# The end of a two-layer transformer kernel: one product moved ahead of two others on the matrix engine, and eleven additions moved behind the last splits and products on the vector engine

## The chip, the cores and the metric

The kernel runs on one core of a Trainium2 chip. The metric is the device time of one execution in microseconds (us), the median of three runs. Five engines work side by side, each through its own queue in the order in which its instructions were written: PE (TensorE, matrix products), DVE (VectorE, elementwise), ACT (ScalarE, functions and copies), POOL (GpSimd, elementwise and transfers with computed addresses) and SP (SyncE, plain transfers). They are tied together by semaphores only: an instruction that waits holds all that is behind it in its queue.

## The reference, cut to what matters

The input x has 4 batches of 512 tokens with 256 features. Two layers follow each other, and the change touches the end of the second:

```python
    xn = _layernorm(x, axis=-1)
    x = x + _L1_attn_ref(xn, ...) + _L1_ffn_ref(xn, ...)
    # _L1_attn_ref: u = xn W_in + b_in;  s_t = tanh(u_t + s_(t-1) * gamma + beta);  y = s W_out + b_out
    # _L1_ffn_ref:  8 routed experts, 2 of them for each token, and a shared expert (352 hidden units) for all tokens:
    #               y = sum_k share_k * expert_k(xn) + silu(xn Wg) * (xn Wu) Wd
```

So each output row is the residual row, plus the product of 512 recurrent states with W_out, plus two weighted rows of routed experts, plus a row of the shared expert.

## The kernel before, in words

**Blocks.** Time is cut into four blocks j = 0 to 3 of 128 steps; a block holds 128 x 4 tokens. The residual `xres` stays in on-chip memory, one 128 x 256 tile for each block and batch. All matrix products are made in three passes on fp16 halves: an operand is split into a rounded head and the rest, its tail.

**Units.** The second layer's experts are worked through in 36 units u = 0 to 35 (`UNITS`): three units of the shared expert for block 0, 24 that hold two routed tiles each, then three shared units (`"S", j, g`) for each of the blocks 1, 2 and 3. The end is made of units 33, 34 and 35, the three parts g = 0, 1, 2 of the shared expert for block 3. One shared unit runs through four engines: PE makes the gate and the up product (`shared_gate_up`, L967, by `split_product` at L704); ACT applies silu (L1237); DVE multiplies gate and up (`gated`, L1710, the instruction is L1719); ACT rounds the product to its head `hh` (`h_head`, L1248); POOL subtracts for the tail `hl` (`h_tail`, L1848); and two units later PE multiplies head and tail with the down weights (`shared_down`, L981, the instruction is L995, 12 matmuls of 256 columns), adding the three parts g up in one pair of accumulator banks: `Y[0]` for block 2, `Y[1]` for block 3.

**The states' product.** While the units run, DVE and ACT make the recurrence, one step each in turn (L1707 and L1278), six steps in a unit; the last step lies in unit 33. After it the 128 states of block 3 are split, in four parts c = 0 to 3 of 128 hidden values: ACT makes the heads (`split_states`, L1182), DVE the tails (L1618). `attend` (L796, the instruction is L811) then multiplies them with W_out in 48 matmuls of 256 columns. For block 3 it adds onto the same banks as the shared expert's down products (`onto`), so one addition on DVE takes up both sums.

**The additions on DVE.** `shared_add(j)` (L1631, the instruction is L1642) adds a block's banks onto `xres`, in two halves of two batches each. `combine(i)` (L1646, the instruction is L1654), called addition i below, adds the routed expert row that POOL has fetched with `gather(i)` (L1889, the instruction is L1898): i runs from 0 to 31, with i // 8 the block, i // 2 % 4 the batch and i % 2 which of the two experts. The additions 16 to 23 belong to block 2, 24 to 31 to block 3. Each waits for the one before it to be complete (L1650).

**What sets the order.** It is written out by hand in tables: `UNIT_FRONT` (what stands at the head of a unit, on each engine that has such a function), `GATHERS` and `COMBINES` (which gathers and additions go with which unit, at its end), and `COMBINED_BEFORE` (how many additions go ahead of each `shared_add`). For the end of the kernel before, this gives these queues:

- PE: unit 34: gate and up of g=1, then the down products of unit 32 (block 2, g=2). Unit 35: gate and up of g=2, then the down products of unit 33 (g=0). After the units (L1087 to L1090): the down products of units 34 and 35, then `attend` for block 3.
- DVE: unit 33: its product and additions 19 to 21. Unit 34: tails of states c=0 and 1, the unit's product, additions 22 to 24. Unit 35: `shared_add(2)`, tails c=2 and 3, the unit's product, additions 25 to 27. After the units: additions 28 to 31, `shared_add(3)`.
- ACT: unit 34: heads c=0 and 1, silu, head `hh` of unit 33. Unit 35: heads c=2 and 3, silu, head of unit 34. After the units: head of unit 35, which waits for the down products of unit 33, whose buffer it takes.
- POOL: unit 33: gathers 25 to 27. Unit 34: tail `hl` of unit 33, gathers 28 to 30. Unit 35: tail of unit 34, gather 31. After the units: tail of unit 35. Gather i waits until addition i-16 is done, since 16 row buffers go round.
- SP: for each block, when its additions and its `shared_add` are done, two transfers of 256 KB to the output, one for each half (L684).

Of the kernel before, what the change touches and what calls it, by code (L numbers as in the profile page):

```python
# [27 lines left out]
BATCH, SEQ, DIM = 4, 512, 256  # L28
KD = DIM // P
BLOCKS = SEQ // P  # L30
# [7 lines left out]
E1, K1, SHARED = 8, 2, 2  # L38
# [11 lines left out]
KH = HIDDEN // P  # L50
# [24 lines left out]
SHARED_ROWS = (120, 120, 112)  # L75
# [3 lines left out]
UNITS = ([("S", 0, g) for g in range(3)]  # L79
         + [("R", group, q) for group in (0, 1) for q in range(TILES // 2)]  # L80
         + [("S", j, g) for j in (1, 2, 3) for g in range(3)])
DENSE0 = BLOCKS * CH0
# [6 lines left out]
def build(nc, x, weights, consts, vectors, out):  # L89
# [10 lines left out]
    with ctx:  # L100
# [3 lines left out]
        def sem(name):  # L104
            return ctx.enter_context(nc.semaphore(name))
# [101 lines left out]
        def bank(name):  # L207
            return ctx.enter_context(nc.psum_tensor(name, [P, 512], f32))
# [4 lines left out]
        Y = [[bank("Y00"), bank("Y01")], [bank("Y10"), bank("Y11")]]  # L213
# [50 lines left out]
        down_done = sem("down_done")  # L264
# [34 lines left out]
        combined = sem("combined")  # L299
# [45 lines left out]
        def stages(phase):  # L345
# [56 lines left out]
            elif 1 < phase:  # L402
# [22 lines left out]
            26: [("attend", (2, Y[1]))],  # L425
            32: [("shared_add", (1, Y[1]))],
            34: [("split_states", (3, 0)), ("split_states", (3, 1))],
            35: [("shared_add", (2, Y[0])), ("split_states", (3, 2)), ("split_states", (3, 3))],
        }
        GATHERS = {**{18 + n: (2 * n, 2 * n + 2) for n in range(8)}, 30: (16, 19), 31: (19, 22), 32: (22, 25),  # L430
                   33: (25, 28), 34: (28, 31), 35: (31, 32)}
        COMBINES = {**{19 + n: (2 * n, 2 * n + 2) for n in range(8)}, 32: (16, 19), 33: (19, 22), 34: (22, 25),
                    35: (25, 28)}
        COMBINED_BEFORE = (0, 16, 25, 28)
        SORTER_MADE = 6
        UNIT_WOVEN = {3: ("norm", 3, 0, 2), 4: ("norm", 3, 12, 2), 7: ("route", 7, 0, 1), 8: ("route", 7, 6, 1),
                      9: ("place", 3, 0, 1), 10: ("place", 3, 6, 1), 11: ("table", 1, 0, 1), 12: ("table", 1, 6, 1)}
# [33 lines left out]
        def after(eng, semaphore, value):  # L471

            if not isinstance(value, int) or value > 0:
                eng.wait_ge(semaphore, value)

        def kind(n):

            return UNITS[n - DENSE0][0] if n >= DENSE0 else "D"

        def dense_units(n):  # L480

            return sum(1 for m in range(DENSE0, n) if kind(m) == "S") + min(n, DENSE0)
# [53 lines left out]
        def block_of_gather(i):  # L536

            return i // (K1 * BATCH), i // K1 % BATCH, i % K1
# [152 lines left out]
        def _(pe):  # L691
# [100 lines left out]
            def w_out(c, part):  # L792
                slot, off = (REC + c, HIDDEN) if c < 2 else (REC + 2, (c - 2) * DIM)
                return W[:, slot, part, off:off + DIM]

            def attend(j, pair):  # L796

                pe.wait_ge(states_out, KH * (j + 1))
                onto = j == BLOCKS - 1
                if j == 0:  # L800
                    pe.wait_ge(u_copied, KH * (BLOCKS - 1))
                elif j == 1:
                    pe.wait_ge(rank_read, BLOCKS)
                    pe.wait_ge(u_copied, KH * BLOCKS)
                elif j == 2:
                    pe.wait_ge(attended, 4)
                for b in range(BATCH):
                    n, bank_ = 0, pair[b // 2][:, b % 2 * DIM:(b % 2 + 1) * DIM]
                    for c in range(KH):
                        for sp_, wp in PRODUCTS:  # L810
                            last = nc.tensor.matmul(bank_, SH[:, sp_, BATCH * c + b, :], w_out(c, wp),  # L811
                                                    start=n == 0 and not onto, stop=n == 3 * KH - 1,
                                                    skip_group_check=True)
                            n += 1
                    if b % 2:
                        last.then_inc(attend_done, 1)
# [129 lines left out]
            def down(j, c, a, start=False, stop=False):  # L946
                pe.wait_ge(htail_done, j * CH0 + c + 1)
                act = (hh, hl)
                for dh in range(KD):
                    last = split_product(Y[j % 2][dh][:, :], [  # L950
                        (lambda p_: weight(CHUNK0 + c, p_, 2 * KD * P + dh * P), lambda p_: act[p_][:, a, :])],
                        start=start, stop=stop)
                last.then_inc(down_done, 1)
# [25 lines left out]
                product(U[a], KD).then_inc(up_done, 1)  # L979

            def shared_down(n, j, g):  # L981
                a, rows, stop = n % 2, SHARED_ROWS[g] + (g == 0), g == 2 and j < BLOCKS - 1
                pe.wait_ge(htail_done, dense_units(n + 1))
                if g == 0:
                    pe.wait_ge(pieces_split, SHARED_PIECE + 1)
                    pe.wait_ge(attended, 2 if j == 0 else 2 * (BLOCKS - 1))
                    if j == 2:
                        pe.wait_ge(tile_y, TILES)
                    elif j == BLOCKS - 1:
                        pe.wait_ge(shared_added, 4)  # L990
                act = (hh, hl)
                acc = Y[j % 2]
                for b in range(BATCH):
                    for m, (wp, ap) in enumerate(PRODUCTS):
                        last = nc.tensor.matmul(  # L995
                            acc[b // 2][:, b % 2 * DIM:(b % 2 + 1) * DIM], act[ap][0:rows, a, b * P:(b + 1) * P],
                            W[0:rows, SHARED_DOWN, wp, g * DIM:(g + 1) * DIM],
                            start=g == 0 and m == 0 and b % 2 == 0, stop=stop and m == 2, skip_group_check=True)
                last.then_inc(down_done, 1)
# [66 lines left out]
            def downs(n):  # L1066
                if n < DENSE0:
                    down(BLOCKS - 1, CH0 - 2 + n % 2, n % 2, stop=n % 2 == 1)
                elif kind(n) == "R":
                    tile_downs(n)  # L1070
                else:
                    shared_down(n, *UNITS[n - DENSE0][1:])

            for u, (what, at, part) in enumerate(UNITS):
                n = DENSE0 + u
# [9 lines left out]
                    tile_gate_up(n, 1)  # L1085
                downs(n - 2)
            n = DENSE0 + len(UNITS)  # L1087
            downs(n - 2)
            downs(n - 1)
            attend(BLOCKS - 1, Y[1])  # L1090


        @block.scalar
# [239 lines left out]
        def _(dve):  # L1333
# [288 lines left out]
            def attend(j, pair):  # L1622
                dve.wait_ge(x_added, 2 * (j + 1))
                for half in range(2):
                    dve.wait_ge(attend_done, 2 * j + half + 1)
                    rows = xres[:, j, 2 * half:2 * half + 2, :]
                    nc.vector.scalar_tensor_tensor(out=rows, in0=pair[half][:, :].rearrange("p (b d) -> p b d", b=2),
                                                   scalar=Y_DESCALE, in1=rows, op0=ALU.mult, op1=ALU.add)\
                      .then_inc(attended, 1)

            def shared_add(j, pair):  # L1631

                dve.wait_ge(attended, 2 if j == 0 else 2 * (BLOCKS - 1))
                after(dve, combined, COMBINED_BEFORE[j] if j < BLOCKS - 1 else K1 * BATCH * BLOCKS)
                dve.wait_ge(x_added, 2 * (j + 1))
                if j < BLOCKS - 1:
                    dve.wait_ge(down_done, dense_units(DENSE0 + UNITS.index(("S", j, 2)) + 1))
                for half in range(2):
                    if j == BLOCKS - 1:
                        dve.wait_ge(attend_done, 2 * j + half + 1)  # L1640
                    rows = xres[:, j, 2 * half:2 * half + 2, :]
                    nc.vector.scalar_tensor_tensor(out=rows, in0=pair[half][:, :].rearrange("p (b d) -> p b d", b=2),  # L1642
                                                   scalar=Y_DESCALE, in1=rows, op0=ALU.mult, op1=ALU.add)\
                      .then_inc(shared_added, 1)

            def combine(i):  # L1646

                j, b, k = block_of_gather(i)
                dve.wait_ge(yg_loaded[i % RING_YG], 16 * (i // RING_YG + 1))
                after(dve, combined, i)  # L1650
                dve.wait_ge(attended, 4 if j < 2 else 6)
                dve.wait_ge(shared_added, 2 if j < 2 else 4 if i < COMBINED_BEFORE[2] else 6)
                rows = xres[:, j, b, :]
                nc.vector.scalar_tensor_tensor(out=rows, in0=YG[:, i % RING_YG, :], scalar=share_of[:, j, k, b:b + 1],  # L1654
                                               in1=rows, op0=ALU.mult, op1=ALU.add).then_inc(combined, 1)
# [109 lines left out]
            for u in range(len(UNITS)):  # L1765
                n = DENSE0 + u
# [28 lines left out]
                unit_step(5)  # L1795
                for i in range(*COMBINES.get(u, (0, 0))):
                    combine(i)
            for i in range(COMBINED_BEFORE[3], K1 * BATCH * BLOCKS):
                combine(i)
            shared_add(BLOCKS - 1, Y[1])  # L1800

# [208 lines left out]
```

## Time and profile before

| what | value |
|---|---|
| median of three runs | 701.4 us (700.51, 701.4, 704.57) |
| the profiled execution: its own time | 703.51 us |
| the profiled execution: its span, first to last instruction | 701.8 us |
| PE busy | 632.3 us (90% of the span) |
| DVE busy | 485.5 us (69%) |
| ACT busy | 368.8 us (53%) |
| POOL busy | 254.3 us (36%) |
| mean granted clock of PE | 0.97 |

The span is what the trace covers; some 1.7 us of the execution lie outside it. A row's time is from the start of the span. Engine shares are averages over the whole kernel and say little on its last 25 us, to which the change belongs. The granted clock is 1.00 where PE runs at 2.4 GHz and 0.50 where it runs at 1.2 GHz.

### The profile page before, as it was taken

The numbers are of one execution on the slowest core, as the hardware profiler recorded it, in microseconds if no ns is written. First come the engines' busy times: TensorE is split into PE (matmuls) and PEld (weight loads), VectorE is DVE, ScalarE is ACT, GpSimd is POOL, SyncE is SP. The second block draws the span as 40 slices with busy tenths as digits, with TensorE's granted clock in tenths as the row PEclk, the third lists the DMA queues.
The fourth block names the chain that finished last, engine by engine and source line by source line (L and its number), as shares of the span: only waits on it lengthen the run. The fifth ranks groups of instructions, "written<-read, shape, count | busy, mean of one in ns | idle before, by whom it ended". The sixth has DMA issues, their size and how long they took to land.

```text
span 701.8 us, 12651 instructions
## 1 busy us (share of the span) xinstructions
PE 632.3 (90%) x3607; PEld 344.4 (49%) x3607; DVE 485.5 (69%) x1515; ACT 368.8 (53%) x1008; POOL 254.3 (36%) x267
## 2 busy tenths in 40 slices
PE   6999999999899988989999978999868899888976
PEld 2664444544444433444544433454454577566644
DVE  7965775667835777875787876667783656774685
ACT  3445455456446456467556555645456647563450
POOL 5246222222241235332134423123511352662582
PEclk8999999999999999999999999999997999999997
DMA  8105478753675238545445520507222254851132
GB/s 303 50 1 182 158 253 258 247 178 102 217 287 177 92 120 244 186 141 172 158 154 181 191 90 1 206 11 118 68 54 61 78 150 124 175 152 65 53 106 83
DMA packets 91228, 99.06 MB, mean 141 GB/s; under 512 B 30478, under 2 KB 81774, under 8 KB 90734
## 3 DMA queue, kind: packets, MB, share of 16 engines
q10 hardware_dynamic: 45840, 46.40, 20.3%
q1 hardware_dynamic: 39950, 37.21, 18.1%
q0 software_dynamic: 5376, 14.69, 7.0%
q8 instruction: 30, 0.49, 0.3%
q14 instruction: 32, 0.26, 0.1%
HBM read 27.96 MB, written 64.03 MB: 131 GB/s over the span
## 4 chain that ended last, share of the span: by engine, by line
PE 34%; DVE 21%; issue 17%; ACT 13%; POOL 6%; DMA 3%; POOLq 1%; ACTq 0%; DVEq 0%
PE Y L704 10%; DVE zbuf L1707 8%; PE G L704 6%; PE U L704 5%; ACT RING L1278 5%; PE U L1024 3%; PE Y L811 3%; POOL hl L1848 2%; PE Y L1059 2%; POOL W L1898 2%; ACT scr L1237 2%; ACT hh L1248 2%; DVE scr L1724 2%; DVE scr L1719 1%; DMA yrows<-scr 1%
## 5 line engine op out<-in xcount | busy, mean ns | idle before, releaser
L1848 POOL TENSOR_TENSOR hl<-scr,hh 128x512 f16<-128x512 f32 (+2 forms) x100 | 117.6, 1176 | 305.3 <-ACT hh L1248 303.8
L1707 DVE TENSOR_TENSOR_SCAN zbuf<-gam,RING 128x32 f32<-128x32 f32 x512 | 155.6, 304 | 90.8 <-ACT RING L1278 89.8
L1278 ACT ACTIVATE RING<-zbuf 128x16 f32<-128x16 f32 x512 | 111.0, 217 | 178.3 <-DVE zbuf L1707 172.6
L704 PE MATMUL G<-xT,W 128*128 128x512 f16 (+2 forms) x600 | 148.1, 384 | 10.6 <-ACT scr L1237 5.8
L704 PE MATMUL U<-xT,W 128*128 128x512 f16 (+2 forms) x600 | 147.7, 383 | 0.0
L704 PE MATMUL Y<-hh,W 128*128 128x512 f16 x352 | 119.7, 381 | 17.7 <-POOL hl L1848 17.4
L704 PEld LDWEIGHTS G<-xT,W 128*128 128x128 f16 (+3 forms) x600 | 59.9, 103 | 78.2 <-issue 13.1
L1719 DVE TENSOR_TENSOR scr<-scr,U 128x512 f32<-128x512 f32 (+2 forms) x100 | 67.4, 674 | 43.9 <-PE U L704 30.3
L704 PEld LDWEIGHTS U<-xT,W 128*128 128x128 f16 (+3 forms) x600 | 61.9, 103 | 69.7 <-issue 2.3
L1237 ACT ACTIVATE scr<-G 128x512 f32<-128x512 f32 (+2 forms) x100 | 58.7, 587 | 43.0 <-PE G L704 42.8
L1248 ACT ACTIVATE hh<-scr 128x512 f16<-128x512 f32 (+2 forms) x100 | 61.8, 618 | 31.8 <-DVE scr L1724 24.6
L704 PEld LDWEIGHTS Y<-hh,W 128*128 128x128 f16 (+1 forms) x352 | 34.4, 98 | 71.0 <-POOL hl L1848 24.7
L704 PE MATMUL Y<-hl,W 128*128 128x512 f16 x176 | 66.9, 380 | 0.0
L1724 DVE TENSOR_TENSOR scr<-scr,CS 128x512 f32<-128x512 f32 x88 | 62.7, 712 | 0.7
L1917 POOL DMA_DIRECT2D yrows<-scr x48 | 26.8, 559 | 68.2 <-issue 67.0
L1059 PE MATMUL Y<-W,hh 88*128 x192 | 33.9, 279 | 9.4 <-DVE hl L1737 8.8
L1884 POOL DMA_INDIRECT xrows<-XR,row_id x32 | 35.4, 1106 | 8.0 <-issue 7.5
L704 PE MATMUL Y<-xT,W 128*128 128x512 f16 x144 | 35.2, 396 | 1.9 <-DVE gexp L1420 1.9
L1898 POOL DMA_INDIRECT W<-yrows,row_id x32 | 33.4, 1044 | 8.9 <-issue 6.6
L1024 PE MATMUL U<-W,BD 128*128 x144 | 26.7, 325 | 6.3 <-DVE scr L1731 4.2
L1024 PE MATMUL U<-W,CS 128*128 x144 | 27.5, 330 | 4.5 <-DVE scr L1731 3.5
L1618 DVE SCALAR_TENSOR_TENSOR SH<-RING,SH 128x512 f16<-128x512 f32 (+1 forms) x16 | 17.0, 1086 | 15.6 <-ACT SH L1182 15.6
(198 smaller groups left out, 833.6 us busy)
## 6 DMA issues: line engine op xcount, KB each, us to landing
xrows<-zeros ACTq DMA_DIRECT2D x15, 1280.0 KB, 5.8
yrows<-zeros ACTq DMA_DIRECT2D x12, 1536.0 KB, 6.0
stage<-weights SPq DMA_DIRECT2D x20, 384.0 KB
yrows<-scr POOLq DMA_DIRECT2D x48, 128.0 KB
yrows<-zeros ACTq DMA_DIRECT2D x3, 1408.0 KB, 5.6
stage<-weights SPq DMA_DIRECT2D x14, 256.0 KB
parked<-RING SPq DMA_DIRECT2D x1, 3520.0 KB, 12.7
W<-parked SPq DMA_DIRECT2D x1, 3520.0 KB, 11.3
```

Of the source, the lines that this page charges most:

```text
L704: last = nc.tensor.matmul(bank_, w(wp), act(ap), start=start and n == 0, stop=stop and n == count - 1)
L1024: last = nc.tensor.matmul(U[t][:, 0:2 * FE], XG[r % RING_XG][:, t, xp * KD + kd, :], w[:, :, :, at:at + FE].rearrange("p o g n -> p (o g) n"),
L1059: last = nc.tensor.matmul(bank_[:, t * DIM:(t + 1) * DIM], act[ap][0:HF, a, at:at + P], routed_down[0:HF, half, wp, DS(experts[n][t], 1), ...
L1237: nc.scalar.activation(sg[a][rows, :], G[rows, :], ACT.Silu, scale=1.0 / W_SCALE).then_inc(silu_done, 1)
L1248: nc.scalar.activation(hh[rows, a, :], h32[a][rows, :], ACT.Copy).then_inc(hhead_done, 1)
L1278: nc.scalar.activation(RING[:, (t + 1) % RING_T, ::2], zbuf[:, 1::2], ACT.Tanh).then_inc(state_done, 1)
L1707: nc.vector.tensor_tensor_scan(zbuf[:, :], gam[:, :], RING[:, t % RING_T, :], 0.0, ALU.mult, ALU.add)\
L1719: nc.vector.tensor_tensor(h32[a][rows, :], sg[a][rows, :], U[a][rows, :], ALU.mult).then_inc(gated_done, 1)
L1724: nc.vector.tensor_tensor(h32[a], h32[a], spread_slot(phase), ALU.mult).then_inc(h_done, 1)
L1848: nc.gpsimd.tensor_tensor(hl[rows, a, :], h32[a][rows, :], hh[rows, a, :], ALU.subtract)\
L1884: nc.gpsimd.indirect_dma_start(xrows, bass.IndirectOffsetOnAxis(row_id[:, j, b, k:k + 1], 0), XR[:, b, :], None).then_inc(scattered, 16)
L1898: nc.gpsimd.indirect_dma_start(YG[:, i % RING_YG, :], None, yrows, bass.IndirectOffsetOnAxis(row_id[:, j, b, k:k + 1], 0))\
```

## The change

PE's queue has `attend` for block 3 ahead of the down products of units 34 and 35, and the mark of the end of the accumulation moves from `attend` to the last down product. On DVE, `shared_add(2)` moves from the head of unit 35 to behind the units, and with it the additions 22 to 27, which stood at the ends of units 34 and 35; the tails c=2 and 3 and the product of unit 35 move ahead of them. `shared_add(2)` now stands ahead of the additions 22 to 24 instead of behind them. `shared_add(3)` waits for the last down products as well as for `attend`. An addition of a token's first expert (even i) no longer waits for the addition before it. No instruction is added or taken out.

```diff
@@ UNIT_FRONT @@
-            35: [("shared_add", (2, Y[0])), ("split_states", (3, 2)), ("split_states", (3, 3))],
+            35: [("split_states", (3, 2)), ("split_states", (3, 3))],
@@
-        COMBINES = {**{19 + n: (2 * n, 2 * n + 2) for n in range(8)}, 32: (16, 19), 33: (19, 22), 34: (22, 25),
-                    35: (25, 28)}
-        COMBINED_BEFORE = (0, 16, 25, 28)
+        COMBINES = {**{19 + n: (2 * n, 2 * n + 2) for n in range(8)}, 32: (16, 19), 33: (19, 22)}
+        COMBINED_BEFORE = (0, 16, 22)
@@ PE, attend @@
-                                                    start=n == 0 and not onto, stop=n == 3 * KH - 1,
+                                                    start=n == 0 and not onto, stop=n == 3 * KH - 1 and not onto,
@@ PE, shared_down @@
-                a, rows, stop = n % 2, SHARED_ROWS[g] + (g == 0), g == 2 and j < BLOCKS - 1
+                a, rows, stop = n % 2, SHARED_ROWS[g] + (g == 0), g == 2
@@ PE, after the units @@
             n = DENSE0 + len(UNITS)
+            attend(BLOCKS - 1, Y[1])
             downs(n - 2)
             downs(n - 1)
-            attend(BLOCKS - 1, Y[1])
@@ DVE, shared_add @@
-                if j < BLOCKS - 1:
-                    dve.wait_ge(down_done, dense_units(DENSE0 + UNITS.index(("S", j, 2)) + 1))
+                dve.wait_ge(down_done, dense_units(DENSE0 + UNITS.index(("S", j, 2)) + 1))
@@ DVE, combine @@
-                after(dve, combined, i)
+                after(dve, combined, i if k else 0)
@@ DVE, after the units @@
-            for i in range(COMBINED_BEFORE[3], K1 * BATCH * BLOCKS):
+            shared_add(2, Y[0])
+            for i in range(COMBINED_BEFORE[2], K1 * BATCH * BLOCKS):
                 combine(i)
             shared_add(BLOCKS - 1, Y[1])
```

## Rows read from the trace of the kernel before

**Rows 1.** Chain that ended last: start us, us, what.
```profile
630.85 5.26 PE Y L811 x48
...
686.43 1.46 POOL W L1898
...
689.74 2.74 PE Y L995 x12
692.48 6.01 PE Y L811 x48
698.51 0.69 DVE xres L1642
```

**Rows 2.** Windows of 1 us: busy us of PE, PEld, DVE, ACT, POOL; then granted clock.
```profile
643.00:644.00 1.00, 1.00 (x4) 0.50 (x3) 0.00 (x0) 0.50 (x2) 0.41 (x1) 0.50 0.04 16
687.00:688.00 1.00, 1.00 (x8) 0.68 (x5) 1.00 (x3) 0.22 (x1) 0.89 (x1) 0.53 0.63 224
693.00:694.00 1.00, 1.00 (x7) 0.72 (x6) 0.00 (x0) 0.00 (x0) 0.00 (x0) 0.55 0.00 0
```

**Rows 3.** Timeline of PE: start us, duration us, instruction, [idle before it <- releaser].
```profile
641.67 0.61 PE L704 MATMUL G<-xT,W 128*120 128x512 f16 x2 [2.04 <-DVE hl L1737]
...
681.51 0.28 PE L995 MATMUL Y<-W,hh 121*128 121x256 f16 x1 [0.67 <-POOL hl L1848]
...
682.73 0.27 PE L995 MATMUL Y<-W,hh 121*128 121x256 f16 x1
...
686.33 0.28 PE L995 MATMUL Y<-W,hh 120*128 120x256 f16 x1 [3.33 <-POOL hl L1848]
```

**Rows 4.** Timeline of DVE, from the product of unit 34 to the last addition.
```profile
679.40 0.70 DVE L1719 TENSOR_TENSOR scr<-scr,U 120x512 f32<-120x512 f32 x1
679.99 1.75 DVE L1654 SCALAR_TENSOR_TENSOR xres<-W,share_of,xres 128x256 f32<-128x256 f32 x1
...
683.01 0.69 DVE L1642 SCALAR_TENSOR_TENSOR xres<-Y,xres 128x512 f32<-128x512 f32 x1
683.62 0.68 DVE L1642 SCALAR_TENSOR_TENSOR xres<-Y,xres 128x512 f32<-128x512 f32 x1
684.21 1.00 DVE L1618 SCALAR_TENSOR_TENSOR SH<-RING,SH 128x508 f16<-128x508 f32 x1
685.12 1.97 DVE L1618 SCALAR_TENSOR_TENSOR SH<-RING,SH 128x508 f16<-128x508 f32 x1
687.02 0.67 DVE L1719 TENSOR_TENSOR scr<-scr,U 112x512 f32<-112x512 f32 x1
...
688.18 0.48 DVE L1654 SCALAR_TENSOR_TENSOR xres<-W,share_of,xres 128x256 f32<-128x256 f32 x1
688.76 1.20 DVE L1654 SCALAR_TENSOR_TENSOR xres<-W,share_of,xres 128x256 f32<-128x256 f32 x1
690.05 0.48 DVE L1654 SCALAR_TENSOR_TENSOR xres<-W,share_of,xres 128x256 f32<-128x256 f32 x1
...
691.78 0.48 DVE L1654 SCALAR_TENSOR_TENSOR xres<-W,share_of,xres 128x256 f32<-128x256 f32 x1
```

**Rows 5.** Timeline of ACT: heads of the states c=2 and 3, and the last head.
```profile
677.54 2.07 ACT L1182 ACTIVATE SH<-RING 128x508 f16<-128x508 f32 x2
...
687.78 0.63 ACT L1248 ACTIVATE hh<-scr 112x512 f16<-112x512 f32 x1 [7.02 <-DVE scr L1719]
```

**Rows 6.** Timeline of POOL: the tails of units 33, 34 and 35.
```profile
680.29 1.17 POOL L1848 TENSOR_TENSOR hl<-scr,hh 120x512 f16<-120x512 f32 x1
...
685.10 1.17 POOL L1848 TENSOR_TENSOR hl<-scr,hh 120x512 f16<-120x512 f32 x1
...
688.49 1.19 POOL L1848 TENSOR_TENSOR hl<-scr,hh 112x512 f16<-112x512 f32 x1 [0.60 <-ACT hh L1248]
```

**Rows 7.** Transfers issued in 687:688, 676:694 and 699:702: count, KB, median us to landing.
```profile
W<-yrows,row_id POOLq DMA_INDIRECT x1, 3.2
...
out<-xres SPq DMA_DIRECT2D x2, 256.0 KB, 3.3
...
out<-xres SPq DMA_DIRECT2D x1, 256.0 KB, 2.1
```

## The prediction

> **What bounds the kernel now.** The change touches only the end, so I read the chain that ended last first. From 686.43 us it is short: the last gather on POOL, a tail on POOL, the down products of unit 35 (689.74), the 48 states' products right behind them (692.48 in the chain), and the second half of `shared_add(3)` at 698.51 [rows 1]. The reader is to see that the last 9 us are PE alone, with an addition and a transfer behind it, while DVE, ACT and POOL have finished: the last routed addition ends at 691.78 + 0.48 = 692.26 [rows 4].
>
> The second view is PE's timeline, for what PE did before that. It had nothing to do for 3.33 us ahead of 686.33, where the down products of unit 34 waited for POOL's tail [rows 3]. The windows show the second price of that idle time: from 687 on the granted clock is 0.53, so 1.2 GHz, and still 0.55 at 693 [rows 2]. The states' product therefore took 6.01 us of the chain, against 5.26 us for an equal one at 630.85 [rows 1].
>
> The third view is DVE's timeline: why could the states' product not fill the hole? Its last operand, the tail c=3, ends at 685.12 + 1.97 = 687.09 [rows 4], though ACT had the heads ready at 677.54 + 2.07 = 679.61 [rows 5]. Between lie three additions and both halves of `shared_add(2)`, from 679.99 to 684.30 [rows 4]. The product of unit 35 follows at 687.02, and ACT idles 7.02 us until it comes [rows 5].
>
> **The change, part by part.** The queues are the same up to the product of unit 34 at 679.40, so I start there.
>
> *Tails c=2 and 3.* They follow the product of unit 34 and begin at 679.99, where the first of the moved additions stood. An undisturbed one takes 1.00 us and the next begins 0.91 later (684.21, 685.12) [rows 4]. But POOL's tail of unit 33 runs from 680.29 to 681.46 [rows 6], and DVE instructions that meet such a tail are held: the addition at 679.99 took 1.75 and ended at 681.74, the one at 688.76 took 1.20 and ended at 689.96; both ends are 0.28 after the end of the POOL tail [rows 4, 6]. The tail c=3, which met the POOL tail of 685.10, took 1.97 instead of 1.00 [rows 4, 6]. So c=2 takes about 2.1 us, to 682.1, and c=3 another 1.0, less the overlap: 683.05.
>
> *The states' product.* PE ends the down products of unit 33 at 682.73 + 0.27 = 683.00 [rows 3], so `attend` starts at 683.1, and it waits for nothing else that is late. What is queued behind its wait is the down products of units 34 and 35: they would start at 686.33 and about 689.1 at the earliest, so the wait costs them nothing, but the 48 products do. PE has no hole then, and I take the clock at 1.00: 5.26 us [rows 1], to 688.35. The 12 down products of unit 34 and the 12 of unit 35 follow. Twelve take 681.51 to 683.00, 1.49 us, and the last begins 1.22 after the first [rows 3]; the next set begins some 1.31 after the first. That makes 688.35 + 1.31 + 1.49 = 691.15.
>
> *The last unit on its way there.* The product of unit 35 moves from 687.02 to 683.0. ACT's last head, which waits for it and for the down products of unit 33, goes from 687.78 to about 683.7. POOL's last tail gains less: it stands behind gather 31, which ends at 686.43 + 1.46 = 687.89 [rows 1], so it runs 687.9 to 689.1, only 0.6 earlier than now [rows 6]. It is needed at 689.66. Nothing in POOL's queue is moved, and gather 31 waits for addition 15, long past.
>
> *The eleven additions.* Ten `combine` and `shared_add(2)`, in two halves, now lie behind the product of unit 35. The step from a product to what follows is 0.59, and between two halves 0.61 [rows 4]; so `shared_add(2)` begins at 683.6 and addition 22 at 684.8. One addition to the next is (691.78 - 690.05) / 3 = 0.577 us [rows 4]. The waits that are dropped at even i appear nowhere as a duration of their own; the bounds are no gain, and a step like that of overlapping instructions (0.91 of 1.00 for the tails, so 0.48 to about 0.42), 0.15 less at four places. I take no gain, the row of the same instruction. POOL's tails of 685.10 and 687.9 each hold one: addition 23 until 686.27 + 0.28 = 686.55, and addition 27 until 689.07 + 0.28 = 689.35; the ones that overlap the start of a POOL tail by under 0.2 are let through, as at 688.18 [rows 4, 6]. Then 28 to 31 follow from 689.44 in steps of 0.577, and the last ends at 691.65. Gather 31 lands at 686.43 + 3.2 = 689.6 [rows 1, 7], in time even 1 us later. If the first hold takes addition 22 as well, all is 0.57 later; with the shorter steps 0.3 earlier.
>
> *The end.* `shared_add(3)` now needs additions, states and down products. Additions end at 691.65, PE at 691.15, so it starts at 691.74. Both halves come after the last of these, 0.61 + 0.68 = 1.29 us, to 693.03; before, the first half was done beside PE's last products and only 0.69 lay behind PE. The change loses 0.60 there. From the last half's end at 698.51 + 0.69 = 699.20 to the end of the span were 2.60 us [rows 1], with one transfer that landed in 2.1 [rows 7]. Two transfers 0.6 apart are bounded by 2.1 and by the 3.3 of the pair of block 2 [rows 7], which also met gathers; I take 0.30 more, 2.9. On SP, block 2's transfers now wait until addition 23, 686.55 instead of 683.70; they land by 690, before those of block 3 that stand behind them.
>
> **Sum.** The span ends at 693.03 + 2.90 = 695.93 instead of 701.80: 5.9 us less. The profiled execution itself took 703.51, so it would be 697.6; it lies 2.1 us above the median of 701.4, to which the forecast refers: 695.5 us.
>
> A rule that speaks otherwise: the Trainium skill, SBUF — State Buffer, section "Who interferes with whom", says that the port pair shared by VectorE and GpSimd is an exclusive lock that the instruction which starts first keeps to its end. The addition at 679.99 began 0.30 before the POOL tail of 680.29 and was the one held, while the tail kept its 1.17 us [rows 4, 6], so the trace does not agree here.
>
> **The rivals.** *PE ends last.* If the instruction that begins first is not held, the additions run through, ending about 2 us earlier, and POOL's last tail is late by at most 0.48, still ahead of 689.66. Then PE's 691.15 sets the end: `shared_add(3)` from 691.2, span end 695.4, 6.4 us less, 695.0 us. For it: the addition at 688.18 was not held. (By the Trainium skill, SBUF — State Buffer, section "Who interferes with whom", this is what should happen.) Against it: three of the instructions that met a POOL tail were [rows 4].
>
> *A stretch of low clock.* A pause of 2.04 us at 641.67 was followed by a clock of 0.50 at 643 [rows 2, 3], so a hole of 3 us is not needed. If the pauses ahead of 683 (0.67 us at 681.51 [rows 3]) are enough, about 6.5 us of PE's work run at half speed, as between 687 and 693.5 [rows 2], and lose 3.25 us: 698.7 us. Against it: with that pause already in the trace the clock came down only after the long hole.
>
> *POOL late.* If gather 31 and the last tail slip by 1.5 us against the DVE instructions that now run beside them, the last down products end at 692.3 and the additions about as much later: 697.0 us.
>
> *Slower than before: the low clock all through.* The place is PE between 683 and the end, the price is that of the 12 products of unit 35 at the low clock, 2.74 us [rows 1]: 48 take 10.96 and two sets of 12 another 5.48, ending at 699.5; with both halves behind it and 2.9 of transfer the span ends at 703.8, 2.0 us more: 703.4 us. It decides once PE loses 6.4 us, so if almost all of these products run at 1.2 GHz. Against it: the longest low stretch seen at this end was 6.5 us, after a hole that the change closes.
>
> **How the numbers follow.** The forecast with DVE's additions ending last gets 0.60; PE last 0.17; POOL late 0.07; a low stretch, or a gain lost in the spread of a median of three, 0.12; slower 0.04. A measurement here can tell about 0.5%, 3.5 us, from no change, so faster means below 697.9. The first three cases are faster, less some 0.04 for their edge: 0.80. Same gets 0.16 and slower 0.04. The range begins 1.4 us under the PE case, for the spread of the runs shown (the fastest lay 0.9 under the median) and for transfers that do not meet: 693.6. It ends just above the low-clock case, at 698.8.
>
> **What would show it.** Right: the 48 states' products begin near 683 with no pause above 0.7 us before them and last about 5.3; the granted clock stays near 1.00 until 691; ACT's idle time ahead of its last head falls from 7.02 to about 3; the last addition ends at 691 to 692.5, at most 1 us behind PE; both halves of `shared_add(3)` stand together behind it; the span is 695 to 697. Wrong: a clock of 0.5 in the windows of 683 to 691; a last POOL tail after 689.7; tails c=2 and 3 that still end after 685; or more than 3.5 us between the last half and the span's end.

## The result and the profile after

| | before | changed |
|---|---|---|
| median | 702.84 us (22 runs) | 700.36 us (22 runs, 694.41 to 704.91) |
| profiled execution, its own time | 703.51 us | 697.96 us |
| its span | 701.8 us | 696.2 us |
| ratio of times | | 0.9956, 95% interval 0.9936 to 0.9976 |

The gain is 2.5 us by the medians and 703 x 0.0044 = 3.1 us by the ratio (1.7 to 4.5), about half of the 5.9 us forecast. The median lies above the range, which ended at 698.8. (The median of before rose by 1.4 us with more runs.)

The profiled execution seems to say otherwise: its span is 5.6 us shorter, close to the forecast. But half of that comes from ahead of the change. The product of unit 34, from which the forecast reckoned, starts at 676.53 instead of 679.40 [rows 4], 2.87 us earlier, though nothing ahead of it was moved; only the dropped waits of the even additions reach further forward, and with them put back (below) that product still starts at 677.42. In the changed kernel's execution the clock stayed at 1.00 at 643, where it had been at 0.50 [rows 2]. From the start of that product to the end of the span, called the **stretch** from here on, it is 701.8 - 679.40 = 22.40 us before and 696.2 - 676.53 = 19.67 us after: 2.73 us less, in line with the medians.

What PE and DVE do in the stretch is close to what was forecast. PE's timeline, changed kernel:

```profile
679.20 0.28 PE L994 MATMUL Y<-W,hh 121*128 121x256 f16 x1 [1.21 <-POOL hl L1847]
...
680.52 5.41 PE L810 MATMUL Y<-W,SH 128*128 128x256 f16 x48
...
688.28 0.27 PE L994 MATMUL Y<-W,hh 112*128 112x256 f16 x1
```

The hole of 3.33 us [rows 3] is gone, the 48 states' products run right behind the down products of unit 33, and PE ends at 688.55, 12.0 us after the start of the stretch (19.1 before). The windows show the clock that goes with it, 1.00 where 0.53 stood before, and, in the first row, the difference ahead of the change [rows 2]:

```profile
643.00:644.00 1.00, 1.00 (x10) 0.78 (x9) 0.61 (x2) 0.28 (x2) 0.54 (x1) 1.00 0.35 127
...
683.00:684.00 1.00, 1.00 (x11) 0.90 (x10) 1.00 (x1) 0.00 (x0) 0.98 (x2) 1.00 0.29 82
...
687.00:688.00 1.00, 1.00 (x12) 0.89 (x10) 0.91 (x3) 0.00 (x0) 0.00 (x0) 1.00 0.05 8
```

DVE's timeline, to be held against [rows 4]:

```profile
676.53 0.69 DVE L1717 TENSOR_TENSOR scr<-scr,U 120x512 f32<-120x512 f32 x1
677.13 2.83 DVE L1617 SCALAR_TENSOR_TENSOR SH<-RING,SH 128x508 f16<-128x508 f32 x2
679.88 0.67 DVE L1717 TENSOR_TENSOR scr<-scr,U 112x512 f32<-112x512 f32 x1
680.48 1.27 DVE L1640 SCALAR_TENSOR_TENSOR xres<-Y,xres 128x512 f32<-128x512 f32 x2
681.89 7.67 DVE L1652 SCALAR_TENSOR_TENSOR xres<-W,share_of,xres 128x256 f32<-128x256 f32 x10
...
689.66 1.29 DVE L1640 SCALAR_TENSOR_TENSOR xres<-Y,xres 128x512 f32<-128x512 f32 x2
```

A row that ends in x10 is ten instructions, from the start of the first to the end of the last. The tails come first, the eleven additions behind the last product, and `shared_add(3)`, which begins 1.1 us after PE's end, ends at 690.95. ACT idles 2.83 us ahead of its last head instead of 7.02 [rows 5]. Two of the ten routed additions are held by POOL's tails (the rest take 0.48):

```profile
682.88 1.85 DVE L1652 SCALAR_TENSOR_TENSOR xres<-W,share_of,xres 128x256 f32<-128x256 f32 x1
...
684.83 0.48 DVE L1652 SCALAR_TENSOR_TENSOR xres<-W,share_of,xres 128x256 f32<-128x256 f32 x1
685.23 1.82 DVE L1652 SCALAR_TENSOR_TENSOR xres<-W,share_of,xres 128x256 f32<-128x256 f32 x1
```

and these are POOL's tails of units 33, 34 and 35, in its timeline, with a gather between the last two [rows 6]:

```profile
677.75 1.40 POOL L1847 TENSOR_TENSOR hl<-scr,hh 120x512 f16<-120x512 f32 x1
...
683.28 1.17 POOL L1847 TENSOR_TENSOR hl<-scr,hh 120x512 f16<-120x512 f32 x1
684.60 0.97 POOL L1897 DMA_INDIRECT W<-yrows,row_id  x1 [0.16 <-issue]
685.59 1.17 POOL L1847 TENSOR_TENSOR hl<-scr,hh 112x512 f16<-112x512 f32 x1
```

So everything has been computed 14.42 us after the start of the stretch, and yet the span goes on for 5.25 us, to 696.2, where 2.60 lay behind the last half before. The chain that ended last stops at DVE's last addition and does not say why. Where a chain ends well ahead of the span, the instructions that close the program are the next thing to read. They all carry L100. Changed kernel, the instructions of that line; the columns are engine, kind, count, duration in ns (smallest, median, largest) and start:

```profile
L100 POOLq EVENT_SEMAPHORE  x2: 17/17/17, 696.1 to 696.1; - x2
...
L100 POOLq DRAIN  x1: 14617/14617/14617, 681.4 to 681.4; - x1
L100 PEldq DRAIN  x1: 1735/1735/1735, 686.9 to 686.9; - x1
L100 DVEq DRAIN  x1: 1264/1264/1264, 689.7 to 689.7; - x1
L100 SPq COMPARE_BRANCH  x1: 41/41/41, 693.3 to 693.3; - x1
...
L100 SPq EVENT_SEMAPHORE  x1: 17/17/17, 696.2 to 696.2; - x1
```

Each engine closes with a DRAIN, then all meet. SP is through its last output wait at 693.3. PE's drain ends at 688.6, DVE's at 691.0, and POOL's at 681.4 + 14.62 = 696.0; POOL then signals at 696.1 and the others finish at 696.2. A DRAIN's row can begin while the engine still works (POOL's at 681.4, its last tail only at 685.59), so its end says more than its length. The waits of SP say the same, under the wrong name: 2.7 us are put down to PE, which was long done.

```profile
SPq L100 <- PEq L100: 2.7, 1, 2.7
SPq L100 <- DMA out<-xres: 2.0, 1, 2.0
```

The same lines in the kernel before:

```profile
L100 POOLq DRAIN  x1: 10482/10482/10482, 688.5 to 688.5; - x1
...
L100 SPq COMPARE_BRANCH  x1: 41/41/41, 701.4 to 701.4; - x1
```

There too POOL's drain was long, 10.48 us, but it ended at 698.9, 2.5 us before SP's last output had landed. In both kernels it ends about 9.25 us after POOL's last tail: 689.68 to 698.93, and 686.76 to 696.0. That suggests a floor which the forecast did not have: the program can't end earlier than some 9.25 us after POOL's last instruction.

### The profile page after: what moved, and what is told of

The parts are those of the page before. It is cut to its first block and busy times, and to the rows that moved or that the text cites. A ratio compares the mean times of both kernels' runs of the same rounds, so it can differ in the third digit from the quotient of the medians.

```text
span 696.2 us, 12636 instructions
## 1 busy us (share of the span) xinstructions
PE 625.8 (90%) x3607; PEld 341.9 (49%) x3607; DVE 483.6 (69%) x1515; ACT 369.4 (53%) x1008; POOL 254.4 (37%) x267
## 5 line engine op out<-in xcount | busy, mean ns | idle before, releaser
L703 PE MATMUL G<-xT,W 128*128 128x512 f16 (+2 forms) x600 | 146.0, 379 | 10.2 <-ACT scr L1236 5.8
L703 PE MATMUL U<-xT,W 128*128 128x512 f16 (+2 forms) x600 | 145.8, 379 | 0.0
L1247 ACT ACTIVATE hh<-scr 128x512 f16<-128x512 f32 (+2 forms) x100 | 61.9, 619 | 27.2 <-DVE scr L1722 24.2
L703 PE MATMUL Y<-xT,W 128*128 128x512 f16 x144 | 33.8, 384 | 1.9 <-DVE gexp L1419 1.9
L886 PE MATMUL U<-W,xT 128*128 128x512 f16 x96 | 25.7, 407 | 2.8 <-POOL W L1814 2.8
## 6 DMA issues: line engine op xcount, KB each, us to landing
parked<-RING SPq DMA_DIRECT2D x1, 3520.0 KB, 12.8
```

The lines of the kernel that those rows point to most:

```text
L703: last = nc.tensor.matmul(bank_, w(wp), act(ap), start=start and n == 0, stop=stop and n == count - 1)
L1247: nc.scalar.activation(hh[rows, a, :], h32[a][rows, :], ACT.Copy).then_inc(hhead_done, 1)
```

## Experiments

Lengths are the stretch, from the start of unit 34's product on DVE to the end of the span, in the profiled execution; ratios are to the kernel before, run on the same chip. A length comes from one execution of each kernel; how much it varies between executions of the same kernel was not measured. Theory 1 is the floor by POOL's drain.

### One late instruction on POOL

```diff
             h_tail(DENSE0 + len(UNITS) - 1, (DENSE0 + len(UNITS) - 1) % 2)
+            pool.wait_ge(shared_added, 2 * BLOCKS - 1)
+            nc.gpsimd.memset(late[:, :], 0.0)
```

> Lengths are taken from the start of unit 34's product on DVE to the end of the span: 22.4 us in the kernel before, 19.7 us in the changed one. Theory 1: POOL's closing DRAIN ends a fixed time, about 9.3 us, after the last instruction of POOL (before: 689.68 to 698.97, hidden behind the last output; changed: 686.76 to 696.0, the end of the span). One memset of 128x1 that waits for the first half of shared_add(3) then comes at about 13.8 us and the drain ends 9.3 us behind it: the stretch is 23.2 us, 3.5 more than in the changed kernel, and the median is at or above that of the kernel before. Rival 2, the drain is counted from the last gather or its landing: the memset is done long before the drain's end, the stretch stays at 19.7 (within 0.5). Rival 3, the end of the span has to do with the two output transfers or another engine and not with POOL: 19.7 too.

Measured: the stretch is 704.1 - 679.88 = 24.2 us, ratio 1.0012 (0.9988 to 1.0037). A memset of 0.10 us takes back the whole gain. Its timeline row on POOL, then the closing rows of the same run:

```profile
694.56 0.10 POOL L1931 MEMSET late<- 128x1 f32 x1 [4.70 <-DVE xres L1641]
```
```profile
L100 POOLq DRAIN  x1: 9352/9352/9352, 694.5 to 694.5; - x1
L100 SPq COMPARE_BRANCH  x1: 41/41/41, 697.5 to 697.5; - x1
```

The drain ends at 703.9, 9.2 us after the memset, and SP had been ready at 697.5. Rivals 2 and 3, which wanted 19.7, fall. The length is 1.0 over the forecast mainly because the last addition itself came at 15.2 instead of 14.4 us: the tails c=2 and 3 were held longer here (3.53 us for both, against 2.83).

### The last tail on DVE

```diff
+            def tail_here(n):   # on DVE
+                rows, a = slice(0, rows_of(n)), n % 2
+                dve.wait_ge(hhead_done, dense_units(n) + 1)
+                dve.wait_ge(htail_done, dense_units(n))
+                nc.vector.tensor_tensor(hl[rows, a, :], h32[a][rows, :], hh[rows, a, :], ALU.subtract)\
+                  .then_inc(htail_done, 1)
             shared_add(2, Y[0])
+            tail_here(DENSE0 + len(UNITS) - 1)
@@ POOL @@
-            h_tail(DENSE0 + len(UNITS) - 1, (DENSE0 + len(UNITS) - 1) % 2)
```

> The tail of unit 35 is made on DVE behind shared_add(2), so POOL's last instruction is gather 31, which ended 9.0 us after the start of unit 34's product. Theory 1 (drain about 9.3 us behind POOL's last instruction of any kind): the drain ends at 18.3 and the stretch is 18.4, about 1.2 us less than 19.7; a second hold of DVE is gone as well, so the last output (16.8 in the changed kernel) stays under it. Rival 2 (drain counted from the last gather, whose end was 10.5 us and whose start 11.4 us ahead of the drain's end): no change, 19.5 to 19.7. Rival 3 (POOL does not matter): the stretch follows the last addition, which loses a hold of 1.3 us and gains a tail of 0.7: 19.1.

Measured: 699.0 - 679.82 = 19.2 us, ratio 0.9936 (0.9910 to 0.9963). The length alone decides nothing: it is 0.8 over theory 1, under rival 2, and next to the 19.1 of rival 3. The rows decide. POOL's last instruction, and its drain:

```profile
687.65 1.87 POOL L1905 DMA_INDIRECT W<-yrows,row_id  x1 [0.16 <-issue]
```
```profile
L100 POOLq DRAIN  x1: 17007/17007/17007, 681.7 to 681.7; - x1
```

The gather ends at 689.52, the drain at 698.7: 9.2 us again, where rival 2 wanted 10.5. SP's last wait ended at 696.9, 1.8 us ahead of the drain, so rival 3 falls here too. The drain follows whatever POOL did last, tail, memset or gather. What the forecast missed is the gather's own time, 1.87 us beside DVE's tail instead of 0.97.

### PE's new order alone, DVE's new order alone

Each run keeps one engine's part of the change and has the other's as in the kernel before; the first lines that differ from it:

```diff
...
+            attend(BLOCKS - 1, Y[1])
             downs(n - 2)
             downs(n - 1)
-            attend(BLOCKS - 1, Y[1])
```
```diff
...
-            35: [("shared_add", (2, Y[0])), ("split_states", (3, 2)), ("split_states", (3, 3))],
+            35: [("split_states", (3, 2)), ("split_states", (3, 3))],
...
```

> PE's new order alone, DVE's as before: the states' product stands ahead of the last two down products, but its last operand still ends some 7.7 us after the start of unit 34's product, as before. My theory (both parts are needed): PE waits in attend from 3.6 to 7.8 us, the clock falls to 0.5 after that pause, the products end at 18.5 to 19.5, and with both halves of the last addition behind them the stretch is 22.0 to 23.5, no gain or up to 1 us lost. Rival (PE's order is what brings the gain, since the states' product fills the hole): 19.7 to 20.5.

> DVE's new order alone, PE's as before: splits and the last product come early, but the states' product stays last on PE. My theory (both parts are needed): POOL's tails still stand behind the gathers, PE keeps its hole of about 3 us ahead of unit 34's down products and a low clock after it, and the 48 products end at about 18, the stretch is 21 to 22, at most 1.2 us less than before. Rival (DVE's order brings the gain): 19.7 to 20.2. Theory 1 is not tested here: the drain, about 9.3 us after the last tail, ends before the last output.

Measured: PE alone 702.4 - 680.71 = 21.7 us, ratio 0.9991 (0.9961 to 1.0020); DVE alone 700.5 - 678.46 = 22.0 us, ratio 0.9975 (0.9951 to 1.0000). By the ratios alone DVE's part can't be told from the whole change, as its interval holds 0.9956; the lengths and rows tell them apart. In the stretch neither part brings more than 0.7 of the 2.7 us. PE alone, its timeline:

```profile
688.44 6.97 PE L811 MATMUL Y<-W,SH 128*128 128x256 f16 x48 [4.14 <-DVE SH L1618]
```

The products wait 4.14 us for the tail c=3, and the clock falls after that pause: they take 6.97 us. The forecast of 22.0 or more was 0.3 too long; the low clock lasted only some 3.4 us (0.62, 0.50, 0.50 and 0.67 in the windows from 688 to 692). DVE alone, PE's timeline:

```profile
686.16 0.40 PE L994 MATMUL Y<-W,hh 120*128 120x256 f16 x1 [3.83 <-POOL hl L1848]
...
691.26 5.96 PE L810 MATMUL Y<-W,SH 128*128 128x256 f16 x48
```

All operands of the states' product are there, but in PE's queue it stands behind down products that wait 3.83 us for POOL. In both the drain ends ahead of the last output.

### The tails of three units on DVE, in the changed order and in the one of before

```diff
                 unit_step(5)
+                if u >= 34:
+                    tail_here(n - 1)
                 for i in range(*COMBINES.get(u, (0, 0))):
@@ DVE, after the units, changed order (in the one of before: behind the additions 25 to 27) @@
             shared_add(2, Y[0])
+            tail_here(DENSE0 + len(UNITS) - 1)
@@ POOL @@
-                if kind(n - 1) != "R":
+                if kind(n - 1) != "R" and u < 34:
                     h_tail(n - 1, (n - 1) % 2)
-            h_tail(DENSE0 + len(UNITS) - 1, (DENSE0 + len(UNITS) - 1) % 2)
```

> The tails of units 33, 34 and 35 are made on DVE, right behind a product or shared_add(2), so POOL has only gathers from gather 25 on. Theory 1 (POOL's closing drain, 9.25 us behind its last instruction, is what cut the gain): the last gather ends about 7.0 us after the start of unit 34's product, the drain at 16.3, and no hold is left on DVE; the additions end at 11.1, shared_add(3) at 12.5, its transfers land at 15.0. The stretch from the start of unit 34's product to the end is 16.4 us, 3.3 less than in the changed kernel (19.7), the median about 0.8% under the kernel before. Rival (the three tails only move 0.7 us each onto DVE, which ends last anyway): the stretch is 19 to 20.

> The kernel before with the tails of units 33, 34 and 35 on DVE, to see what the change is worth where POOL's drain is no floor. My theory: tail 34 comes at 7.3 us and tail 35 at 9.6 us after the start of unit 34's product, PE keeps a hole of 4.5 us and its low clock, the states' product ends at 17 to 18 and the stretch is 20 to 21 us; against 16.4 in the changed order with the same tails the change is worth about 4 us instead of 2.7. Rival (the change's worth is 2.7 us by itself and the drain takes nothing from it): the stretch is 19 if the one with the changed order is 16.4.

Measured: changed order 699.1 - 680.99 = 18.1 us, ratio 0.9945 (0.9922 to 0.9968); order of before 703.6 - 683.20 = 20.4 us, ratio 0.9979 (0.9964 to 0.9994). The first is a miss, 1.7 us too long: four of the last seven gathers took 1.5 to 1.9 us instead of 0.95, so POOL's last gather ended 8.6 us into the stretch instead of 7.0. Its drain (680.1 + 18.7 = 698.8) was still the floor, 1.3 us behind SP's last wait, and the last addition itself had to wait for that gather:

```profile
693.29 0.48 DVE L1652 SCALAR_TENSOR_TENSOR xres<-W,share_of,xres 128x256 f32<-128x256 f32 x1 [1.83 <-DMA W<-yrows,row_id]
```

So this pair, 2.3 us apart, does not tell what the change is worth without the floor; the next but one does.

### The waits between additions put back

```diff
-                after(dve, combined, i if k else 0)
+                after(dve, combined, i)
```

> The changed kernel with the wait of every addition for the one before it. An odd addition and the even one after it then start 0.58 us apart again instead of 0.40, at four places among the last ten; two of them are taken up by holds, so the last addition is 0.3 to 0.7 us later. Theory 1: POOL's drain sets the end, so the stretch stays at 19.7 us, within 0.3. Rival (DVE sets the end): 20.0 to 20.4.

Measured in one execution: 696.6 - 677.42 = 19.2 us, 0.2 below the forecast of 19.7 within 0.3 and away from the rival. The ten additions take 8.24 us instead of 7.67, the last half ends 15.4 instead of 14.4 us into the stretch, and the end does not move out: POOL's drain ends at 682.6 + 13.75 = 696.4, SP was through at 695.2. DVE did not set the end. That the stretch is 0.5 shorter fits POOL, whose last tail ended 9.7 us into it, against 10.2 in the changed kernel.

```profile
683.16 8.24 DVE L1652 SCALAR_TENSOR_TENSOR xres<-W,share_of,xres 128x256 f32<-128x256 f32 x10
```

### More tails on DVE

The edit is the one above, from `u >= 31` (units 30 to 35), then from `u >= 30` (units 29 to 35), the latter in both orders.

> The same for the tails of units 30 to 35. Theory 1 with POOL as the bound since the gathers began: POOL gives up another three tails of 1.25 us each, its drain comes ahead of the last output, and the stretch from the start of unit 34's product is set by DVE and the output: 15.0 to 15.5 us. Its start comes earlier as well, since the gathers no longer stand behind three tails and three holds of the recurrence fall away: 1 to 3 us. The median is 1.0 to 1.3% under the kernel before. Rival (the recurrence sets the pace ahead of the end, and the tails on DVE stretch it by 0.7 us each): the start comes 0 to 2 us later, the median is no better than that of the run with three tails.

> The changed order with the tails of units 29 to 35 on DVE: one more than with units 30 to 35, and the one that stood ahead of gather 16. Lengths from the start of POOL's tail of unit 27, ahead of all that is moved, to the end: 50.8 us in the kernel before, 47.8 in the changed one, 43.1 with the tails of units 30 to 35 (where POOL's drain still ended 1.3 us after the last output had landed). Theory 1: POOL is 1.3 us earlier, the drain ends ahead of the last output, the stretch is 41.9 to 42.4 us and from the start of unit 34's product 15.6 to 16.2; the median is 1.1 to 1.3% under the kernel before. Rival (gathers run slower the more DVE does beside them, POOL still ends last): 42.8 to 43.2.

> The order of the kernel before with the tails of units 29 to 35 on DVE. With POOL out of the way in both, the difference to the run with the changed order is what the change is worth without the drain as a floor. My theory: from the start of unit 34's product to the end 20.0 to 21.0 us, so that the changed order is worth 4.2 to 5.2 us, near the forecast 5.9 less its mis-sized holds, against 2.7 as measured with the drain. Rival (the change's worth is 2.7 us in any case): 18.5 to 19.

| tails on DVE | order | ratio (95%) | stretch | from POOL's tail of unit 27 |
|---|---|---|---|---|
| none | before | 1 | 22.4 | 701.8 - 651.03 = 50.8 |
| none | changed | 0.9956 (0.9936 to 0.9976) | 19.7 | 696.2 - 648.36 = 47.8 |
| 30 to 35 | changed | 0.9896 (0.9878 to 0.9914) | 16.9 | 699.0 - 655.86 = 43.1 |
| 29 to 35 | changed | 0.9864 (0.9829 to 0.9899) | 16.8 | 692.1 - 649.28 = 42.8 |
| 29 to 35 | before | 0.9956 (0.9934 to 0.9978) | 21.2 | 698.9 - 651.73 = 47.2 |

Units 30 to 35: the forecast of 15.0 to 15.5 is missed by 1.4, POOL's drain (673.9 + 24.8 = 698.7) being still 1.3 us behind SP's last wait, but the time is 6.9 us under the median of before, 703.37. With unit 29 as well the rival's number came true, 42.8, but its reason carries only a part. From POOL's tail of unit 27, the first of the gathers began 9.8 us later, against 10.3 with units 30 to 35: only 0.5 of the expected 1.3 us earlier, since it waited 2.22 us for POOL's stores of the routed rows to land. Of that 0.5, slower gathers took back 0.2. Its last gathers there:

```profile
676.72 2.46 POOL L1907 DMA_INDIRECT W<-yrows,row_id  x1 [0.30 <-issue]
679.49 0.95 POOL L1907 DMA_INDIRECT W<-yrows,row_id  x1 [0.30 <-issue]
680.74 1.88 POOL L1907 DMA_INDIRECT W<-yrows,row_id  x1 [0.30 <-issue]
```

and the closing rows of that run, the drain ending at 691.85, 9.2 us after the last gather and 1.3 after SP:

```profile
L100 POOLq DRAIN  x1: 24547/24547/24547, 667.3 to 667.3; - x1
...
L100 SPq COMPARE_BRANCH  x1: 41/41/41, 690.5 to 690.5; - x1
```

The last two lines of the table are the test of the open point. With the same tails, the changed order is worth 21.2 - 16.8 = 4.3 us of the stretch, not 2.7. (The 21.2 are 0.2 over their forecast. The ratios differ by 0.9%, 6.5 us, with some 3 us of uncertainty either way; in the profiled executions 2.45 us of the difference, 651.73 - 649.28, lay ahead of all that is moved.) So the floor hid part of the gain: in the order of before the drain is no floor (669.8 + 21.8 = 691.6, while SP waits until 698.5), in the changed one it still takes 1.3. The rival's 18.5 to 19 us for the order of before falls in this pair of executions. The changed order with the tails of units 29 to 35 on DVE is the fastest kernel here: median 693.95 us against 703.27 for the kernel before.

## Why the prediction was wrong, point by point

- **What bounds the kernel** was right: the hole of PE, the low clock after it, and the operand held up by additions. In the stretch each part alone brings at most 0.7 of the 2.7 us, so both steps are needed, as argued.
- **Tails c=2 and 3**: forecast to end 3.65 us into the stretch; they ended at 677.13 + 2.83 = 679.96, at 3.43. The sum was right by luck: c=2, forecast to be held for 2.1 us, ran through in 1.05, and c=3, forecast at 1.0, was the one held, for 1.89.
- **The states' product**: forecast 3.7 to 8.95 us into the stretch at clock 1.00; it ran from 4.0 to 9.4, the clock at 1.00. PE's end, forecast at 11.75, came at 12.0. The wait in `attend` cost nothing.
- **The last unit**: POOL's last tail was forecast at 8.5 to 9.7 us and needed at 10.3; it came at 9.06 to 10.2, in time.
- **The additions**: forecast to end at 12.25, they ended at 689.57, at 13.0. The holds were under-sized: 1.85 and 1.82 us for one addition each, 2.7 us over the 0.48 that they take alone, where the working had let two additions lose 0.70 and 0.50. Part of that is a slip against its own rule: addition 26, at 687.80 by its steps, overlaps the POOL tail of 687.9 by 0.38, more than the 0.2 that it lets through, so 26 and not 27 had to be held until 689.35, and the additions to end at 12.8. The dropped waits bring about what the bound allowed: 685.23 - 684.83 = 0.40 instead of 0.577 from an odd addition to the next.
- **The end is the step that failed.** The sum took 2.90 us from the last half to the end of the span, as if SP's output were the last thing. The outputs did behave like that: SP was through at 693.3, 2.35 us after the last half. But the program ended when POOL's drain did, 2.7 us later. Of the 3.1 us that the stretch lies over its forecast of 16.5, the late last half makes 0.8 and this step 2.35 (5.25 instead of 2.90). Without the drain the stretch would be about 17.2 us (SP's 693.3 and the 0.4 that follow it in the kernel before), and the gain 5.2, near the 5.9 forecast; this is an estimate, as no run has the changed order without the drain as its end. The drain was in the trace of before, 10.48 us long, with 2.5 us to spare; a sum that takes 5.9 us off the end of one engine has to ask which other engine ends within 5.9 us.
- **The rivals**: none was this one. "PE ends last" failed on the holds, "a stretch of low clock" and "the low clock all through" on the clock of 1.00, "POOL late" looked at POOL's last tail as an operand and not at what POOL does after it. What was listed as a sign that the forecast is wrong, more than 3.5 us between the last half and the span's end, is what happened: 5.25.
- **The rule weighed there**: the Trainium skill, SBUF — State Buffer, section "Who interferes with whom", lets the instruction that starts first keep the shared port pair. Here too it was not so for additions: the one at 682.88 began 0.40 us ahead of the tail at 683.28 and took 1.85, while the tail kept its 1.17. It was so for the tail c=2, which began 0.62 us ahead of POOL's tail at 677.75 and took 1.05, while POOL's tail took 1.40 instead of 1.17. POOL's gathers fit the rule better, below.

Not settled: what POOL does in its drain. No run shortened it, and none had a POOL without gathers and stores.

## What to carry to other kernels

Before shortening the end of a kernel, list when every engine's closing instruction ends, also those of engines off the critical path, and take the slack to the latest of those that the edit does not move as the most that it can bring. Here that was POOL's drain, 2.5 us ahead of SP's last wait, and the change brought 2.7. The least busy of the four compute engines (36%) had the longest close, so the work to move was its last. Compare profiled executions from an event just ahead of the change; the difference of two spans mixed 2.87 us of chance into a gain of 2.73.

## What the runs showed of the hardware that I had not expected

- POOL's closing DRAIN ended 9.24 to 9.26 us after POOL's last instruction in all twelve profiled executions, whether that was a 1.17 us tail, a 0.10 us memset or a gather. The DRAINs of PE, ACT and DVE ended within 0.06 us of their engine's last instruction.
- Gathers take about 0.95 to 1.0 us on POOL when nothing holds them, but up to 2.46 beside DVE. What is regular is their meeting with DVE's tails of the states. In the twelve runs 51 gathers began inside such a tail; 50 of them ended 0.76 to 0.88 us after it, however much of it was left. The other one, at 676.72 in the run with the tails of units 29 to 35 on DVE, ended 0.76 us after the next tail:

```profile
676.46 1.96 DVE L1617 SCALAR_TENSOR_TENSOR SH<-RING,SH 128x508 f16<-128x508 f32 x2
...
680.73 0.68 DVE L1723 TENSOR_TENSOR hl<-scr,hh 112x512 f16<-112x512 f32 x1
```

Of 58 gathers that began up to 0.5 us ahead of a tail of the states, 56 took 0.94 to 1.10; in the kernel before, one that began at 677.49, ahead of the tail at 677.51, took 0.95. So between these two the one that starts first goes on, as in the Trainium skill's section above. It is seen in these rows and was not tested by itself. For the units' tails that were moved to DVE no such rule comes out: the gather at 680.74 began 0.01 us after DVE's tail at 680.73 and took 1.88, while the one at 679.49 began inside another such tail (678.92 to 679.60) and took 0.95. The slow gathers fit with what was measured, that moving tails from POOL to DVE brought less than their own 1.17 us each.
